# Score matmuls that name all 32 rows of their row group instead of 8 or 9

**Trace summary.** One profiled execution on the slowest core, in us unless ns is written; L12 is line 12 of the kernel. 1 busy time (PEld: TensorE's weight loads), 2 busy tenths in 40 slices (PEclk: granted clock), 3 DMA queues, 4 the chain that ended last, 5 costly groups with the idle time before them and its releaser, 6 DMA issues.

```text
span 3436.0 us, 46802 instructions
## 1 busy us (share of the span) xinstructions
PE 2682.7 (78%) x17705; PEld 1913.2 (56%) x17705; DVE 2233.3 (65%) x4585; ACT 1430.7 (42%) x3688; POOL 834.9 (24%) x453
## 2 busy tenths in 40 slices
PE   4788888888886876878787877758888886677776
PEld 2466666666655774555555555535565555445444
DVE  3478888887878333656666666644544533899887
ACT  1334434434444003555555555512332323444443
POOL 0033333333344200222222222210000000333332
PEclk9778778778788656899989999966777768888887
DMA  1001100110101430000000000000000002443442
GB/s 54 20 32 34 36 32 30 40 32 26 44 32 44 137 141 1 1 1 1 1 1 1 1 1 1 1 33 17 25 17 12 6 16 63 148 144 125 149 137 87
DMA packets 71345, 147.93 MB, mean 43 GB/s; under 512 B 6864, under 2 KB 37072, under 8 KB 70608
## 3 DMA queue, kind: packets, MB, share of 16 engines
q1 hardware_dynamic: 69072, 140.73, 12.5%
q0 software_dynamic: 2048, 4.20, 0.4%
HBM read 135.20 MB, written 9.18 MB: 42 GB/s over the span
## 4 chain that ended last, share of the span: by engine, by line
PE 32%; DVE 15%; issue 12%; ACT 8%; POOL 5%; DMA 1%; SPq 0%; DVEq 0%; POOLq 0%; ACTq 0%
POOL h L2033 4%; ACT pr L1743 3%; PE psum L569 2%; PE psum L573 2%; PE psum L497 2%; PE psum L340 2%; DVE mx L1264 2%; PE psum L761 2%; PE psum L508 2%; PE psum L463 2%; PE psum L318 2%; PE psum L809 2%; PE psum L580 2%; PE psum L799 2%; PE psum L578 1%
## 5 line engine op out<-in xcount | busy, mean ns | idle before, releaser
L1999 POOL TENSOR_TENSOR h<-h,Crep 128x1024 f32<-128x1024 f32 x128 | 383.2, 3004 | 759.5 <-DVE h L1426 759.5
L1981 POOL TENSOR_TENSOR pr<-pr,rsum 128x512 f32<-128x512 f32 x192 | 228.0, 1191 | 756.2 <-DVE rsum L1276 756.2
L1308 DVE TENSOR_REDUCE mx<-psum 128x4 f32<-128x1024 f32 (+1 forms) x192 | 229.0, 1216 | 121.5 <-PE psum L578 121.5
L761 PE MATMUL psum<-h,pack_wf 128*128 128x256 f32 x1024 | 290.8, 448 | 5.4 <-POOL h L1999 5.4
L1426 DVE TENSOR_TENSOR_SCAN h<-dA,h 128x1024 f32<-128x1024 f32 x128 | 290.8, 2286 | 2.4 <-ACT dA L1884 1.8
L761 PEld LDWEIGHTS psum<-h,pack_wf 128*128 128x128 f32 x1024 | 236.5, 236 | 54.5 <-POOL h L1999 6.4
L1787 ACT ACTIVATE pt<-psum 128x1024 f32<-128x1024 f32 x192 | 187.4, 1021 | 146.5 <-PE psum L580 142.4
L1417 DVE TENSOR_TENSOR h<-dtu,psum 128x512 f32<-128x512 f32 x256 | 164.4, 676 | 117.1 <-PE psum L748 71.0
L2033 POOL TENSOR_TENSOR h<-h,Crep 128x1024 f32<-128x1024 f32 x64 | 150.6, 2354 | 350.2 <-DVE h L1185 350.2
L1743 ACT ACTIVATE pr<-psum,nb 128x256 f32<-128x256 f32 (+1 forms) x512 | 211.9, 441 | 31.2 <-DVE nb L1268 31.2
L1884 ACT ACTIVATE dA<-delta,A 128x255 f32<-128x255 f32 x512 | 210.2, 495 | 12.1 <-DVE h L1426 10.7
(11 more groups left out here) (339 smaller groups left out, 5881.6 us busy)
## 6 DMA issues: line engine op xcount, KB each, us to landing
Crep<-c_rows SPq DMA_DIRECT2D x64, 512.0 KB, 3.9
Brep<-bc_rows SPq DMA_DIRECT2D x64, 512.0 KB, 6.3
Crep<-bc_rows SPq DMA_DIRECT2D x64, 512.0 KB, 6.0
w1r<-m_w SPq DMA_DIRECT2D x32, 256.0 KB
w2r<-m_w SPq DMA_DIRECT2D x32, 256.0 KB
pack_wf<-wf SPq DMA_DIRECT2D x1, 3192.0 KB, 10.3
slots<-zero SPq DMA_DIRECT2D x12, 256.0 KB, 3.0
w1s<-s_w SPq DMA_DIRECT2D x8, 256.0 KB
```

The costliest lines, as they stand in the source:

```text
L761: i = pe.e.matmul(YB[:, c * L:(c + 1) * L], w["ident"], h[:, n, :], start=g == 0 and n == 0 and c == 0, stop=g == 3 and n == NG - 1, skip_ ...
L1308: ve.e.tensor_reduce(mx[:, qb, 2 * h:2 * h + 2, groups[0]:groups[-1] + 1], k.psum[:, base:base + 2, :].rearrange("p i (n x) -> p i n x", n ...
L1981: po.e.tensor_tensor(p3, p3, bcast(k.rsum[n][:, 0:len(heads[r])], P * (q + 1), 2), ALU.mult).then_inc(*k.set("normed", 1, b, p, r))
L1999: po.e.tensor_tensor(h[:, :, :], h[:, :, :], k.Crep[n % 3][:, :, :], ALU.mult).then_inc(*k.set("hC", 0, b, g, c))
```

**Timings so far.**

- median of 3 runs: 3434.24 us (3432.38 to 3438.52)
- span of the profiled execution: 3436.0 us
- PE (TensorE matmul) busy: 2682.7 us, 78%
- DVE / ACT / POOL busy: 65% / 42% / 24%
- score matmuls, line 569 ("max"): 2048 records, 151.1 us
- score matmuls, line 573 ("keys"): 2048 records, 150.6 us
- share of the chain that ended last: PE 32%, DVE 15%, issue 12%, ACT 8%; line 569 2%, line 573 2%

**Task.**

```python
B, S, H, NH = (2, 256, 128, 16)     # the kernel gets 16 sequences
hd = H // NH                         # 8
q = proj(Wq, bq); k = proj(Wk, bk); v = proj(Wv, bv)     # b, nh, s, hd
scores = jnp.einsum('bhqd,bhkd->bhqk', q, k) / jnp.sqrt(hd)
scores = jnp.where(causal[None, None], -jnp.inf, scores)
attn = jax.nn.softmax(scores, axis=-1)
out = jnp.einsum('bhqk,bhkd->bhqd', attn, v)
return out.transpose(0, 2, 1, 3).reshape(b, s, h) @ Wo.T + bo
```

**Patch.** Both forms of the score matmul name rows `row` to `row + 31` of their row group where they named 8 or 9. The added rows hold zeros in the keys (row 8 holds 1 in the keys and, in the "max" form, 0 in the queries), so the sums are the same. Columns, number and order of the instructions stay.

```diff
             if kind == "max":
                 q0 = P if nh == 2 else 0
-                pe.e.matmul(banks[r][:, cols], qT[row:row + 8, g, q0:q0 + P], kT[row:row + 8, kg, 0:wid],
+                pe.e.matmul(banks[r][:, cols], qT[row:row + 32, g, q0:q0 + P], kT[row:row + 32, kg, 0:wid],
                             start=n == 0, stop=True, skip_group_check=True)
             else:
                 k0 = 0 if nh == 2 else P
-                pe.e.matmul(banks[r][:, cols], kT[row:row + 9, kg, k0:k0 + P], qT[row:row + 9, g, k0:L],
+                pe.e.matmul(banks[r][:, cols], kT[row:row + 32, kg, k0:k0 + P], qT[row:row + 32, g, k0:L],
                             start=n == 0, stop=True, skip_group_check=True)
```

**Effect.** The edit saved 3.8% of the run time.

The kernel after takes 3302.97 us (median of 4 runs, 3294.93 to 3308.26) against 3436.22 us for the kernel before on the same chip (3432.38 to 3438.52). The ratio is 0.9617, 95% interval 0.9592 to 0.9642: 133 us, 3.8%, faster. The profiled execution spans 3303.4 us.

The account below looks back on a forecast made before the run. The prediction took TensorE to bound layers 0 and 2, with its granted clock as what can move. Layer 2's 64 us and layer 0's 25 us sum to 89 us: 3434 - 89 = 3345 us, range 3270 to 3437 us.

Parts of the forecast that it names:

- At an equal clock a score matmul costs what it did: Score matmuls, layers 0 and 2: no column count or instruction changes, so cost stays; only the granted clock can move.
- The other end that was named: Slower end: more named rows lengthen weight loads or reads, 4096 score records at 10 ns each, 3475 us; slower 0.05.
- Idle time alone does not hold the clock down: Layer 2: 16 us stay at 1.2 GHz though TensorE is busy 15.27 us; matmuls naming 8 of 32 rows count as little work.
- The rival: the clock does not look at rows, 3434 us: Layers 0 and 2: the clock ignores named rows, so nothing changes, 3434 us; within 0.2% had chance 0.21.
- Layer 2 was put at 64 us: Layer 2: some 10 us per turn rise to the high level, TensorE saves about 5, 4 passed on; 16 turns.
- the discount of a fifth: Layer 2: of about 5 us saved per turn only 4 passed on, since waits for maxima and DMA stay.
- Layer 0 was put at 25 us: Layer 0: most cold time beside real gaps, DVE busy 489 of 600 us; 1.5 us for each of 17 turns.

**Why the prediction was right in its mechanism and low in its size.**

**The main cause.** TensorE's granted clock rose where the score matmuls name all 32 rows of their row group (the slices in the diff) instead of 8 or 9: from 0.79 to 0.94 in layer 0 and from 0.76 to 0.91 in layer 2. The two levels are 1.2 and 2.4 GHz. TensorE's busy time fell from 2682.7 to 2491.0 us with the same instructions, and the kernel from 3436 to 3303 us. Four more kernels show that the rows are the cause: with layer 0 alone edited it took 3377 us and only layer 0's clock rose; with layer 2 alone, 3355 us and only layer 2's; with 16 and 24 rows in both, 3394 and 3357 us, in order between 8 and 32. Matmuls that nobody edited got faster with them (layer 0's state sums from 448 to 415 ns on average with layer 0 alone edited).

**"At an equal clock a score matmul costs what it did."** Right. (The "keys" form has the keys on the output's partitions, the "max" form the queries.) Sixteen records of the "keys" matmul take 1.15 us at the high level and 2.09 us at the low level, with 9 rows and with 32. Their weight loads take 181 ns at least and 333 ns at most with 9 rows and with 32. The other end that was named, 10 ns more for each record and 3475 us in all, did not come; the 10 ns were an assumption that no run bears out.

**"Idle time alone does not hold the clock down."** Right. Of 16 us at the low level in layer 2, TensorE was busy for 15.27 us. After the change a turn of layer 2 has two waits of the same length (1.63 us for the maxima, 1.87 us for the DMA of the row maxima). In the turn looked at the clock falls beside them as before, but comes back after about 6 us and not after 16. The Trainium skill, page "TensorE: Matmul & The Clock Gate", part 1, section "HAM oscillation — how this bites in real kernels", puts one kernel's time at the low clock down to waits for DMA in its loop. That the clock falls beside the two waits agrees with that; that naming more rows, with the same waits, shortens the time at the low level does not follow from it, and here the measurement decides.

**"The rival: the clock does not look at rows, 3434 us."** Fell, by the kernels above. Nor did it matter that the added rows carry no data: rows 9 to 31 of each group hold zeros in both the queries and the keys, and naming them raised the clock all the same.

**The step that was off: the size.** Foreseen were 89 us, measured 133 us, so 3345 us against 3303 us, inside the wide range of 3270 to 3437 us. Both terms of the sum were too small.

- Layer 2 was put at 64 us: 10 us fewer at the low level ("cold") in each of the 16 turns, one for each sequence, 5 us less work for TensorE by that, 4 us of it passed on. The 10 us were a guess that no row before gave, and they came: the time at the low level went from about 18 to about 8 us per turn (estimated from the mean clocks 0.72 and 0.85 of the 15 turns). Over these turns, with the same 3549 matmul records, TensorE's busy time fell from 395.9 to 330.9 us and the time from 480.8 to 416.2 us: 4.3 us less work per turn and 4.3 us less time. So the work was a little less than foreseen, but all of it was passed on; the discount of a fifth was not needed, since the waits neither grew nor took up the gain. With another 10 us from the last turn to the end of the scores, the whole part is 75 us (80 us with layer 2 alone edited, of which 74 or 75 us lie in layer 2 itself).
- Layer 0 was put at 25 us: 1.5 us for each of 17 turns, because most cold time was held to stand beside real gaps and DVE (VectorE) was busy for 489 of 600 us. Measured were 57 us, 3.5 us per turn. With layer 0 alone edited the kernel gained 58 us, of which its trace shows 49 us in layer 0 itself. The first reason failed. The clock of 0.79 means that 42% of the time was at the low level, and 0.94 means 12%; thus most of the cold time was not tied to the gaps, and it went when the score matmuls named more rows. The second held: between the first and the last turn's start, with the same 5440 matmul records, TensorE's busy time fell by 816.1 - 709.9 = 106.2 us and the time by 51.8 us, one half. The other half turned into waits: TensorE's waits for two DVE results (lines 748 and 717) grew from 39.6 to 91.3 us, while DVE's own busy time stayed at 757 and 754 us, 80% of the stretch before and 84% after. With only the "keys" form at 32 rows layer 0 got 50 us shorter at a clock of 0.91, so the "max" form added at most 7 us there, which is within what single traces differ by.

**What stays open.** The clock does not rise in step with the row count: in layer 2 it went 0.76, 0.77, 0.82, 0.91 for 8, 16, 24 and 32 rows, in layer 0 0.79, 0.87, 0.86, 0.94. That the effect is graded is shown by the times; by what law is not. Nor is it shown whether the rows of the weight load or those of the moving operand count, since both were changed together. Whether it holds the other way is only hinted at. With layer 1's score matmuls cut to 33 of their 64 rows the kernel took 3449 us, 0.5% more, and layer 1 became 10.5 us longer (913.0 us, against 895.0 to 903.1 us in the seven kernels that leave it alone), but its clock fell only from 0.93 to 0.92 and not to the 0.80 to 0.90 that had been forecast. Those matmuls stand among many over 128 rows, and 33 rows still touch two groups of 32; whether either is the reason is not shown.

**What to carry to other kernels.**

Where TensorE is busy nearly all the time and its granted clock is still low, look at how many rows its matmuls name. A matmul over 8 rows that sits in a row group of 32 with zeros in the other rows can name all 32: nothing else changes in the program, and here it gave 3.8%. Count the gain by stage, as TensorE's busy time that would vanish times the share that the stage passes on. In this kernel that share was all of it in the stage where DVE was about half busy, and half in the one where DVE was some 80% busy and TensorE then waited for it. These are two stages of one kernel, not a rule: look at which waits would grow.

**What the runs showed that was not expected.**

- The clock answers to the rows that a matmul and its weight load name, also where rows 9 to 31 hold zeros in both operands: 3436, 3394, 3357 and 3303 us for 8 (or 9), 16, 24 and 32 rows.
- Naming about half of the rows in layer 1's scores (33 of 64) cost only some 10 us of about 900 us there.
- One form of the score matmul alone gives a good half: the "keys" form with 32 rows and the "max" form with 8 took 3360 us, 76 of the 133 us. Layer 0 got 50 us shorter (clock 0.91, and 49 us with both its forms edited alone), layer 2 only 24 of its 75 us (clock 0.77).
- A stage that nobody edited varied by 8 us from trace to trace (layer 1, 895.0 to 903.1 us).
